# Four places for the paired states, overwritten by their products, and a set of moved waits, in a complex-valued recurrent block on one core

## The diff under test

- Interactions, places: four places in `carry` hold real and imaginary part of the earlier states, a new tile holds their squared magnitudes, and the products overwrite both. An earlier state comes in by two transfers in place of one. A load waits for the cosine of the job four before it, where it had waited for the products of the job two before it.
- First seam (attend to interact): ScalarE's wait for the last attended stores moves from before the first evacuations to its first write into `z_out`; TensorE makes the first two turns ahead of its wait for those evacuations; VectorE begins with the weight differences, and the strengths are scaled in step 2.
- Second seam (interact to measure): SyncE's order of the last cosine loads, the last state store and the last weights changes, the measurement weights are issued by GpSimd, and the order of the gains in NEXT changes.
- Measurement: ScalarE's root inverses always come before the amplitude squares; the last norm comes between the two squares of the last tile; the layer norm takes two full passes where it took three, one of them ahead of the deviation; VectorE's order at the last tile changes.

```diff
+PLACES = 4
-NEXT = [(0, 2), (1, 2), (2, 1), (3, 2), (0, 3), (1, 3), (2, 3), (3, 1)]
+NEXT = [(0, 2), (2, 1), (1, 2), (3, 2), (0, 3), (2, 3), (1, 3), (3, 1)]
...
-        other = carry.buf[:, 0:2 * STATES * D].rearrange("p (s r d) -> p s r d", s=2, r=STATES)
-        dots = [dots_0, carry.buf[:, 2 * STATES * D:2 * STATES * D + RI * D].rearrange("p (r d) -> p r d", r=RI)]
+        other_z = carry.buf[:].rearrange("p (l r d) -> p l r d", l=PLACES, r=RI)
+        place = lambda j: (j + 1) % PLACES
...
-                at_least(sp, s_dot, j - 1)
-                at_least(sp, s_p, j - 1)
+                at_least(sp, s_c, j - PLACES + 1)
                 sp.wait_ge(s_st[k], 16 * (i * NQ + step_of(s)[1] + 1))
-                sp.dma_start(other[:, j % 2], z_dram[i, rows_of(s, k)]).then_inc(s_other[j % 2], 16)
+                sp.dma_start(other_z[:, place(j)], z_dram[i, rows_of(s, k), 0:RI]).then_inc(s_other[place(j)], 16)
+                sp.dma_start(other_m[:, place(j)], z_dram[i, rows_of(s, k), RI]).then_inc(s_other[place(j)], 16)
...
                     store_cosines(s - 2, 0)
+                    if s == STEPS:
+                        first_tile_cosines(1)
                     store_z(s - 2, 1)
...
+                if s == STEPS:
+                    store_z(s - 1, 0)
                 if 2 <= s:
                     store_cosines(s - 2, 1)
...
                     first_tile_rest()
+                    post_rows()
                 if s == STEPS:
-                    first_tile_cosines(1)
-                    post_rows()
+                    first_tile_cosines(2)
...
                 if s == 1:
-                    pe.wait_ge(s_ahi0, n_a)
                     for t in range(n_t):
+                        if t == 2:
+                            pe.wait_ge(s_ahi0, n_a)
                         turn_int(n, t)
...
                 act.wait_ge(s_zf, s * n_z + 3 * t + 1)
+                if s == 0 and t == 0:
+                    act.wait_ge(seam.s_stored, 16 * (NQ * KD + 2))
...
-            act.wait_ge(seam.s_stored, 16 * (NQ * KD + 2))
             act.wait_ge(s_tiny, 1)
...
-                at_least(dve, s_c, done_in_place(j))
-                nc.vector.tensor_tensor(dots[b][:], z[:, k, 0:RI], other[:, j % 2, 0:RI], ALU.mult).then_inc(s_dot, 1)
+                nc.vector.tensor_tensor(other_z[:, place(j)], z[:, k, 0:RI], other_z[:, place(j)], ALU.mult).then_inc(s_dot, 1)
...
-            dve.wait_ge(shared.s_st, 16)
-            nc.vector.tensor_scalar(shared.st_half[:], shared.st[:], -0.5, None, ALU.mult).then_inc(shared.s_half, 1)
+            int_differences(0)
...
-                if t + 2 < TILES and NLATE[t + 2] < 2:
+                if t + 2 < TILES:
                     inverses(t + 2)
...
-                for o in range(RI):
-                    amplitude_squares(t, o)
-                if t + 2 < TILES and NLATE[t + 2] > 1:
-                    inverses(t + 2)
+                amplitude_squares(t, 0)
+                if t == TILES - 1:
+                    norm(t)
+                amplitude_squares(t, 1)
             t = TILES
-            norm(t - 1)
...
+                nc.vector.scalar_tensor_tensor(out=y[:, t], in0=y[:, t], scalar=mv[:, t, 0:1], in1=post_g,
+                                               op0=ALU.subtract, op1=ALU.mult).then_inc(s_yg, 1)
...
-                nc.vector.tensor_scalar(y[:, t], y[:, t], mv[:, t, 0:1], rstd[:, t:t + 1], ALU.subtract, ALU.mult).then_inc(s_yn, 1)
-                nc.vector.tensor_tensor(y[:, t], y[:, t], post_g, ALU.mult).then_inc(s_yg, 1)
-                nc.vector.tensor_tensor(y[:, t], y[:, t], post_be, ALU.add).then_inc(s_yb, 1)
+                nc.vector.scalar_tensor_tensor(out=y[:, t], in0=y[:, t], scalar=rstd[:, t:t + 1], in1=post_be,
+                                               op0=ALU.mult, op1=ALU.add).then_inc(s_yb, 1)
...
             amp_sum(t - 1)
+            norm(t - 1)
+            ampT_lo(t - 1)
             layernorm(t - 2)
-            ampT_lo(t - 1)
-            norm(t - 1)
             layer(t - 1)
```

More of the change, by code:

```diff
@@ L1094, in stage_interact @@
         z = E(nc.sbuf_tensor("z_out", [P, TT, STATES, D], F32, side="right"))
-        prod = E(nc.sbuf_tensor("mag2_products", [P, 2, D], F32, side="right"))
+        other_m = E(nc.sbuf_tensor("mag2_of_others_then_products", [P, PLACES, D], F32, side="right"))
         inv = sb("root_inverses", [P, 2, D])
         cos = sb("cosines", [P, 2, D])
-        dots_0 = sb("dots_0", [P, RI, D])
-        other = carry.buf[:, 0:2 * STATES * D].rearrange("p (s r d) -> p s r d", s=2, r=STATES)
-        dots = [dots_0, carry.buf[:, 2 * STATES * D:2 * STATES * D + RI * D].rearrange("p (r d) -> p r d", r=RI)]
+        other_z = carry.buf[:].rearrange("p (l r d) -> p l r d", l=PLACES, r=RI)
+        place = lambda j: (j + 1) % PLACES
+        late = PLACES - 1
         tiny2 = sb("tiny_squared", [P, 1])
-        s_int, s_oin, s_meas, s_mags0 = seam.s_int, seam.s_oin, sem("meas_rows_in"), sem("first_mags_in")
+        s_int, s_oin, s_meas = seam.s_int, seam.s_oin, sem("meas_rows_in")
         s_dif, s_sum = sem("int_differences"), sem("int_sums")
@@ L1112, in stage_interact @@
         s_st = [sem(f"z_stored_{k}") for k in range(TT)]
-        s_other = [sem(f"other_state_in_{i}") for i in range(2)]
+        s_other = [sem(f"other_state_in_{i}") for i in range(PLACES)]
         s_dot, s_p, s_x = sem("dot_products"), sem("mag2_products_ready"), sem("dots_ready")
@@ L1155, in earlier_in_place, with done_at @@
             return sum(job[2] == JOBS[j][2] for job in JOBS[:j])
-        COS_IN = [16 * (sum(j % 2 == i for j in range(len(JOBS))) +
-                        sum(p // STATES == i and p not in LATE[0] for p in range(len(PAIRS)))) for i in range(2)]
+        COS_IN = [16 * (RI * sum(place(j) == l for j in range(len(JOBS))) +
+                        sum(p // RI == l and p not in LATE[0] for p in range(len(PAIRS)))) for l in range(PLACES)]
+        def done_at(l):
+            return max(j + 1 for j in range(len(JOBS)) if place(j) == l)
         rows_of = lambda s, k: slice((step_of(s)[1] * TT + k) * P, (step_of(s)[1] * TT + k + 1) * P)
@@ L1167, in load_other @@
                 s, k, b, i = JOBS[j]
-                if j < 2:
+                if j < PLACES:
                     sp.wait_ge(s_tf, turn_0(1))
-                at_least(sp, s_dot, j - 1)
-                at_least(sp, s_p, j - 1)
+                at_least(sp, s_c, j - PLACES + 1)
                 sp.wait_ge(s_st[k], 16 * (i * NQ + step_of(s)[1] + 1))
-                sp.dma_start(other[:, j % 2], z_dram[i, rows_of(s, k)]).then_inc(s_other[j % 2], 16)
+                sp.dma_start(other_z[:, place(j)], z_dram[i, rows_of(s, k), 0:RI]).then_inc(s_other[place(j)], 16)
+                sp.dma_start(other_m[:, place(j)], z_dram[i, rows_of(s, k), RI]).then_inc(s_other[place(j)], 16)
             def load_others(s, k):
@@ L1197, in first_tile_mags @@
                 sp.wait_ge(s_c, done_last(1))
+                sp.wait_ge(s_c, done_at(late))
                 for i, n in enumerate(PAIRS[-1]):
-                    sp.dma_start(dots[1][:, i], z_dram[n, 0:P, 2, :]).then_inc(s_mags0, 16)
+                    sp.dma_start(other_z[:, late, i], z_dram[n, 0:P, 2, :]).then_inc(s_other[late], 16)
             def first_tile_rest():
@@ L1203, in first_tile_rest, with first_tile_cosines @@
                 sp.dma_start(shared.z0[:, 0], z_dram[0, 0:P, 0:RI, :]).then_inc(s_zrest, 16)
-            def first_tile_cosines(i):
-                sp.wait_ge(s_dot, len(JOBS) - 1 + i)
-                sp.wait_ge(s_p, len(JOBS) - 1 + i)
+            def first_tile_cosines(l):
+                sp.wait_ge(s_c, done_at(l))
                 for b in range(2):
                     sp.wait_ge(s_cst[b], 16 * sum(job[2] == b for job in JOBS if job[0] <= (N - 1) * NQ))
-                for p in range(STATES * i, STATES * (i + 1)):
+                for p in range(RI * l, RI * (l + 1)):
                     if p not in LATE[0]:
-                        sp.dma_start(shared.cos[:, p], cos_dram[p, 0:P]).then_inc(s_other[i], 16)
+                        sp.dma_start(shared.cos[:, p], cos_dram[p, 0:P]).then_inc(s_other[l], 16)
             def post_rows():
@@ L1237, in _ @@
                     first_tile_mags()
-                if 1 <= s <= STEPS:
+                if 1 <= s < STEPS:
                     store_z(s - 1, 0)
@@ L1265, in _ @@
                     load_rows(s // NQ + 1)
+            pool.wait_ge(s_tf, turn_0(N))
+            for ri, src in enumerate((meas_r, meas_i)):
+                pool.dma_start(rows[:, ri], src.rearrange("(m p) d -> p m d", p=P)).then_inc(s_meas, 16)
         @block.tensor
@@ L1387, in logs @@
                     at_least(act, s_c, done_in_place(j0 + b))
-                    nc.scalar.activation(inv[:, b], prod[:, b], ACT.Ln, bias=tiny2[:]).then_inc(s_inv, 1)
+                    nc.scalar.activation(inv[:, b], other_m[:, place(j0 + b)], ACT.Ln, bias=tiny2[:]).then_inc(s_inv, 1)
```

(60 more changed lines are left out.)

## The computation

```python
# sr, si = enc(...)                       four states (n), 512 wide, real and imaginary
# w = softmax(|q conj(k)| / sqrt(64));    out = w @ v;   attn = out @ Wo.T + bo
R = einsum('bnd,ned->bne', attn_r, int_Wr) - einsum('bnd,ned->bne', attn_i, int_Wi)
I = einsum('bnd,ned->bne', attn_r, int_Wi) + einsum('bnd,ned->bne', attn_i, int_Wr)
phase = arctan2(Ii * Rj - Ri * Ij, Ri * Rj + Ii * Ij)       # for each pair i, j of states
f = cos(phase) * strength[..., None]
sup_r = einsum('bijd,bjd->bd', f, R);  sup_i = einsum('bijd,bjd->bd', f, I)
norm = sqrt(sum(sup_r ** 2 + sup_i ** 2) + 1e-08)
mr = (sup_r @ Mr.T - sup_i @ Mi.T) / norm;  mi = (sup_r @ Mi.T + sup_i @ Mr.T) / norm
out = gelu(layernorm(sqrt(mr ** 2 + mi ** 2) @ post_W.T + post_b))
```

## Where the time went without the edit

| what | value |
|---|---|
| time, median of 3 runs | 1526.23 us (1523.32 to 1527.62) |
| the profiled execution's own time | 1526.73 us |
| its span | 1524.9 us |
| TensorE busy | 1378.9 us (90%) |
| VectorE busy | 1043.0 us (68%) |
| ScalarE busy | 875.9 us (57%) |
| mean granted TensorE clock | 0.955 of full speed |
| interactions, in the span | about 743 to 1282 us |
| measurement, in the span | about 1282 us to the end |

### Its profile

The page is one execution under the profiler, slowest core; times in us unless marked ns, Lnnn a source line. Parts: engine busy times, 40 slices in busy tenths (PEclk is TensorE's granted clock), DMA queues, the critical chain, the costliest instruction groups (busy, mean ns, idle before and its releaser), DMA issues. The chain is left out here.

```text
span 1524.9 us, 27936 instructions
## 1 busy us (share of the span) xinstructions
PE 1378.9 (90%) x10097; PEld 1275.8 (84%) x10097; DVE 1043.0 (68%) x1880; ACT 875.9 (57%) x1524; POOL 271.1 (18%) x161
## 2 busy tenths in 40 slices
PE   6899979999999999997599999999998884999886
PEld 5899879999999999997589898887887874787775
DVE  5600128888889889888243356677889775888973
ACT  3422347777777667666234256666776664655453
POOL 2500003353345237223100100100000000000000
PEclk9999999999999999998789999999999996998998
DMA  7233321141222135114845657769977955643301
GB/s 235 83 118 120 114 83 56 55 138 67 98 96 96 58 122 178 55 55 116 217 102 147 140 154 236 214 179 294 267 216 232 271 187 205 217 179 110 125 1 56
DMA packets 76931, 217.01 MB, mean 142 GB/s; under 512 B 7040, under 2 KB 13504, under 8 KB 72768
## 3 DMA queue, kind: packets, MB, share of 16 engines
q1 hardware_dynamic: 70112, 176.28, 33.2%
q0 software_dynamic: 6752, 39.85, 12.1%
HBM read 131.69 MB, written 84.41 MB: 142 GB/s over the span
## 5 line engine op out<-in xcount | busy, mean ns | idle before, releaser
L67 PE MATMUL bank<-T_then_woT_then_measT_hi,fold_then_intT_hi 128*128 x768 | 220.7, 287 | 9.1 <-DVE fold_then_intT_lo L978 6.0
L68 PE MATMUL bank<-T_then_woT_then_measT_lo,fold_then_intT_hi 128*128 x768 | 217.8, 284 | 0.0
L69 PE MATMUL bank<-T_then_woT_then_measT_hi,fold_then_intT_lo 128*128 x768 | 217.8, 284 | 0.0
L67 PE MATMUL bank<-q_then_out_parts,T_then_woT_then_measT_hi 128*128 128x256 f32 x512 | 152.3, 297 | 20.4 <-DMA q_then_out_parts<-attended 10.6
L67 PEld LDWEIGHTS bank<-T_then_woT_then_measT_hi,fold_then_intT_hi 128*128 128x128 f32 x768 | 147.8, 192 | 13.1 <-issue 6.7
L67 PE MATMUL bank<-fold_then_intT_hi,attn_hi 128*128 128x512 f32 x384 | 150.8, 393 | 2.2 <-DVE attn_lo L1521 2.2
L68 PE MATMUL bank<-fold_then_intT_lo,attn_hi 128*128 128x512 f32 x384 | 150.1, 391 | 0.0
L69 PE MATMUL bank<-fold_then_intT_hi,attn_lo 128*128 128x512 f32 x384 | 149.8, 390 | 0.0
L69 PE MATMUL bank<-q_then_out_parts,T_then_woT_then_measT_lo 128*128 128x256 f32 x512 | 148.4, 290 | 0.0
L68 PE MATMUL bank<-q_then_out_parts,T_then_woT_then_measT_hi 128*128 128x256 f32 x512 | 148.4, 290 | 0.0
L68 PEld LDWEIGHTS bank<-T_then_woT_then_measT_lo,fold_then_intT_hi 128*128 128x128 f32 x768 | 148.0, 193 | 0.0
(11 more groups left out here) (253 smaller groups left out, 3722.5 us busy)
## 6 DMA issues: line engine op xcount, KB each, us to landing
attended<-oT_split SPq DMA_DIRECT2D x17, 2048.0 KB, 7.2
q_then_out_parts<-attended POOLq DMA_DIRECT2D x64, 512.0 KB, 8.7
carry<-states SPq DMA_DIRECT2D x34, 768.0 KB, 6.6
states<-z_out SPq DMA_DIRECT2D x32, 768.0 KB, 4.3
folded_weights<-fold_out SPq DMA_DIRECT2D x32, 384.0 KB, 2.3
carry<-folded_weights SPq DMA_DIRECT2D x32, 384.0 KB, 4.5
cosines_of_pairs<-cosines SPq DMA_DIRECT2D x34, 256.0 KB, 2.4
carry<-cosines_of_pairs SPq DMA_DIRECT2D x34, 256.0 KB, 3.4
```

Source lines behind the costliest of these rows:

```text
L67: nc.tensor.matmul(out, lh, rh, start=first, stop=False)
L68: nc.tensor.matmul(out, lh, rl, start=False, stop=False)
L69: return nc.tensor.matmul(out, ll, rh, start=False, stop=last)
```

## On the chip

Change in run time: -2.6%.

| | before | after |
|---|---|---|
| time, median | 1522.82 us (1519.44 to 1527.62, 6 runs) | 1484.09 us (1482.85 to 1484.34, 6 runs) |
| ratio, 95% interval | | 0.9742 (0.9723 to 0.9762) |
| span of the profiled execution | 1524.9 us | 1481.0 us |
| TensorE busy | 1378.9 us (90%) | 1363.7 us (92%) |
| mean granted clock | 0.955 | 0.971 |

The kernel is faster by 38.7 us of the medians. The two profiled executions lie 43.9 us apart; that one of before took 1526.73 us, 4 us over its median.

The account below looks back on a forecast made before the run. The prediction took TensorE to set the time where the change acts. Its terms, 14 + 5 + 6 + 9 + 3, gave 37 us; with some coming back as other waits, it forecast 1490 us, range 1476 to 1506.

Parts of the forecast that it names:

- TensorE sets the time: Where the change acts, TensorE was taken to set the time, waiting little outside the two seams.
- The 45 us of waits: TensorE's waits outside the two seams between 780 us and the end, read as some 45 us.
- First seam, forecast 14 us: Attend to interact: without ScalarE's 13 us store wait, turns end near 757, next attention product starts near 759; 14 us saved.
- Interactions, forecast 5 us: Four places let loads go earlier; waits behind ScalarE's evacuations (9.3 us) and DMA (some 6 us) shrink, saving 5 us.
- Second seam, forecast 6 us: Interact to measure: cosine loaded earlier, gain needing the last place computed last, final state store about 6 us earlier; 6 us.
- Measurement, forecast 9 us: Root inverses before the squares fill a TensorE wait; bound by waits for amplitude (10.1 us) and low split (7.2 us); 9 us.
- the tail, 3 us: End of the measuring stage: hides a 1.28 us table load and reorders a 1 us low split; 3 us.
- The other side: Cosine-bound loads or early inverses delay state stores or squares 3 us in each of ten steps: 1533 us; slower 0.02.

## Review

### Why the prediction was right, and where it was off

**The outcome.** The forecast was 1490 us (1476 to 1506), and 1484.09 us came. The main cause is that TensorE, which is busy for 90% of the span, waits less: 28.7 of the 43.9 us between the two traces are its idle time. The other 15.2 us are its busy time for the same 10097 matmuls, as the mean granted clock rose from 0.955 to 0.971. The forecast added up waits alone, 37 us in all. Some 29 us of them came: 10.0 at the first seam (forecast 14), 6.7 in the interactions (5), 3.0 at the second seam (6) and 9.3 in the measuring stage with its tail (12). The faster matmuls, which no term named, made up for the rest, so the time came out near partly by luck.

No single part of the change made it. Alone, against 1525.4 us, the first seam's part took 1509.6 us, the measuring stage's part 1510.3 us, and the four places with the second seam 1511.4 us. The three ratios 0.9898, 0.9896 and 0.9904 multiply to 0.970; the whole has 0.974.

**TensorE sets the time.** Right. From the second to the tenth load of attended parts (there is one load a step) TensorE is idle for 0.5 us, and there the change moved nothing: 234.64 us before, 234.70 after. The 45 us of waits that were read outside the seams were too few: TensorE is idle for 58 us there between 780 us and the end, 49.7 of them in the list of waits.

**First seam, forecast 14 us.** Right in mechanism, too large: 9.9 us in the trace of after, 11.1 us with this part alone. ScalarE was to be freed of its wait of 13 us for a store, and so it was: the twelve turns (transposes of the weights on TensorE) ended at 756.66 us in place of 772.93, as forecast (757). The term had two errors. The attended parts came at 760.84 and not 759 us, so the next product started 12.1 us earlier and not 14. And it started at the lower clock, which the forecast had left out. The granted clock (third from the end in a row of the stretch view) of the first 5 us of that product and of the rest up to the second load, in the kernel after and then before:

```profile
760.80:765.80 5.00, 4.96 (x23) 4.96 (x24) 0.54 (x1) 1.42 (x2) 0.00 (x0) 0.50 0.00 0
765.80:775.60 9.80, 9.80 (x78) 9.71 (x78) 5.50 (x8) 4.10 (x8) 0.04 (x1) 0.94 0.01 2
```

```profile
772.90:777.90 5.00, 5.00 (x42) 5.00 (x41) 1.55 (x2) 3.77 (x6) 0.00 (x0) 0.94 0.00 0
777.90:785.00 7.10, 7.10 (x59) 7.04 (x59) 4.49 (x7) 2.27 (x6) 0.00 (x0) 1.00 0.01 2
```

After its wait of 4.18 us TensorE ran at 0.50, the 1.2 GHz level, and did 23 matmuls in 5 us where it had done 42. The product took 14.7 us up to the second load in place of 12.1. The Trainium skill, "TensorE: Matmul & The Clock Gate", section "HAM oscillation — how this bites in real kernels", describes this: a wait for DMA between bursts lets the array fall to half speed, and the next burst starts cold. The trace agrees.

**Interactions, forecast 5 us.** The mechanism, earlier loads, was right, and as a sum of waits the size was near: TensorE's idle time fell by 6.7 us. But the interactions gave 14.3 us, 9.2 between the tenth and the fifteenth load and 5.2 up to the last product. The missed step is the other 7.6 us, which the term had at nothing: busy time of the same 1231 matmuls, with the granted clock up from 0.96 to 1.00. The waits also went another way than read: those behind ScalarE's evacuations stayed at 9.2 us in sum, in ten short ones, and those for attended parts went from 7.9 us to none. With the loads held back as before, and the four places kept, the kernel took 1501.1 us, 17 us more than after, and TensorE was idle for 24.2 us in this stretch, as in the kernels with two places (23.2 to 24.4), in place of 16.4.

One late load reaches TensorE through a chain. In the kernel before it reads so (start, us, engine, line, then idle time and its cause):

```profile
1035.52 0.69 DVE L1548 TENSOR_TENSOR mag_products<-z_out,carry 128x512 f32<-128x512 f32 x1 [3.60 <-DMA carry<-states]
...
1036.25 0.72 ACT L1388 ACTIVATE root_inverses<-mag_products,tiny_squared 128x512 f32<-128x512 f32 x1 [3.31 <-DVE mag_products L1548]
...
1041.84 0.39 PE L67 MATMUL bank<-q_then_out_parts,T_then_woT_then_measT_hi 128*128 128x256 f32 x1 [3.26 <-ACT attn_f_then_z L1355]
```

VectorE waits 3.60 us for the state, ScalarE 3.31 us for the product, and TensorE 3.26 us for a bank that ScalarE, busy without a gap since 1036.25, frees late. The two stretch rows (the granted clock is third from the end) show the wait and the price behind it:

```profile
1038.60:1041.80 3.20, 0.00 (x0) 0.00 (x0) 2.53 (x4) 3.20 (x7) 0.00 (x0) 1.00 1.03 411
1041.80:1046.00 4.20, 3.74 (x20) 3.44 (x21) 4.11 (x8) 3.65 (x6) 0.00 (x0) 0.66 0.61 246
```

The granted clock is 1.00 in the wait and 0.66 in the 4.2 us behind it. This step took 33.3 us before and 28.9 after. The Trainium skill, "DMA: Bandwidth & Descriptors", section "Rules for kernel authors", advises to issue a DMA early and wait on it late; the run with the loads held back shows that this, and not the number of buffers, was the gain.

**Second seam, forecast 6 us.** Too large: 3.0 us, and only 1.4 us against two other kernels with the old order, which are idle for 18.4 us there. ScalarE's wait of 7.75 us for the cosine used last is gone, as forecast. What failed is the step that the final state store leaves 6 us earlier. SyncE's last store of a state, in the kernel before, in the kernel after, and with the load of the last layer's weights put back:

```profile
1278.78 0.32 SPq L1181 DMA_DIRECT2D states<-z_out  x1
```

```profile
1252.01 0.32 SPq L1186 DMA_DIRECT2D states<-z_out  x1
```

```profile
1248.40 0.32 SPq L1186 DMA_DIRECT2D states<-z_out  x1
```

Counted from the end of the last product (1262.55, 1238.80 and 1239.64 us), the store leaves 16.2, 13.2 and 8.8 us behind it, and the measuring stage begins 3.75 us later in all three. The cause of the miss is the order on SyncE: the load of the last layer's weights, moved forward, waits 7.7 us for the last turn of the measurement weights, and the store of a cosine stands behind it. ScalarE then waited 7.0 us for that store. With this one load put back the kernel took 1478.8 us, 5.3 us less than after, and the idle time at the seam was 12.5 us, 4.5 us less than after and 7.5 us less than before.

**Measurement, forecast 9 us, and the tail, 3 us.** The tail was right: from the start of the last square to the end 19.2 us before (1505.65 to 1524.9) and 15.9 us after (1465.09 to 1481.0). The stage with its tail gave 17.1 us between the traces and 15 us alone, not 12. As a sum of waits the 12 us were too many: TensorE's idle time fell by 9.3 us. The wait for the amplitude fell from 10.1 to 2.1 us, but the wait for the low split, which the term had counted too, grew from 7.2 to 8.8 us. The rest, 7.8 us, is busy time, which the term had left out. With ScalarE's root inverses put back behind the squares the kernel took 12.3 us and the stage 12.8 us longer than after: 9.3 us of waits for the amplitude, less 3.5 us that other waits gave back, and 6.9 us of slower matmuls. So the place of the inverses is the main cause here; the layer norm in two passes and the order at the last tile were not tested apart.

**The other side.** A load that waits for the cosine four jobs earlier might have held back SyncE's stores, and the inverses the squares, by 30 us. From the tenth to the fifteenth load the kernel after shows no wait of VectorE for a load, and TensorE's wait for the amplitude fell, so neither came about. The one thing that did stand in SyncE's order was the weights' load.

What stays open: how far the waits set the clock. Behind two single waits the clock was low (0.50 behind 4.18 us, 0.66 behind 3.26 us). Over a stage it is less clear: in the measuring stage the same matmuls took 200.7 us beside 32.5 us of idle time in one kernel and 208.2 us beside 33.4 us in another. From execution to execution the kernel before took 1515.25 us at a mean granted clock of 0.965 and 1529.59 us at 0.954, the kernel after 1482.85 to 1484.34 us at 0.970 to 0.972. So some microseconds of the difference go with the clock of the execution, but even the fastest run of before is 31 us slower than after.

### What to carry to other kernels

Price a wait of the bounding engine as its length and the slower instructions that may follow: here two waits, of 3.26 and 4.18 us, were followed by matmuls at a lower clock, and of 43.9 us saved 15.2 were not waits. Do not take that second part from one trace of each kernel, as it scatters by 7 us in one stage with unchanged code. A buffer more helps when it lets a transfer start earlier; look at what the issuing queue waits for, and follow one late load through the engines to the one that sets the time. When a load is moved forward in an in-order queue, read its own waits first: everything behind it inherits them, here 4.5 us at the seam.

### What the runs showed of the hardware

- After 4.18 us of idle time TensorE ran at 1.2 GHz for about 5 us (granted clock 0.50 there, 0.94 in the next 9.8 us). With the same code at that place, and 4.33 us of idle time, another kernel was back at 0.92 some 3 us after the product began. That difference is 1.3 us of the time up to the next load (31.61 and 30.32 us).
- With the same 1168 matmuls in the measuring stage TensorE was busy for 199.6 to 202.1 us in four kernels that were idle for 24 to 25 us there (granted clock 0.94 and 0.95). In four that were idle for 31 to 35 us it was busy for 200.7, 206.9, 207.8 and 208.2 us (0.95, 0.91, 0.92 and 0.90). More idle time mostly came with a lower clock, but not always.
- The same code of one stage can take 233.2 or 242.4 us in two kernels that differ only in a stage ahead of it, at clocks of 0.95 and 0.92.
